# Side work of VectorE, ScalarE and GpSimd moved to other slots of a hand-scheduled attention and FFN block

## The chip, the cores and the metric

The kernel runs on all 8 cores of one Trainium2 chip. Each core computes two of the 16 batch elements, with no communication between the cores. The metric is the device time in microseconds (us) of the slowest core.

## The reference

A gated cross-attention block of width 512 with 16 heads of 32, followed by a feed-forward network (FFN) of width 2048:

```python
x = x + tanh(g_xattn) * local_attention(layernorm(x), ctx, ctx)   # |i - j| <= 128
x = x + tanh(g_ffn) * ffn(layernorm(x), w1, b1, w2, b2)
# ffn: h = relu(x @ w1.T + b1); out = quant16(quant8(h) @ quant8(w2).T + quant16(b2))
```

The sequence has 512 rows in each batch element. Attention is local: a row sees the keys within 128 positions. The inner activations and w2 are rounded to an 8-bit float, the outputs to a 16-bit one; everything else is float32 in the reference.

## The kernel before, in words

**Blocks and slots.** A core's 1024 rows are 8 blocks `n` of 128 rows (four to a batch element). Every engine runs through the same list of slots, `for t in CLOCK` (t from 0 to 185), and at each slot issues whatever falls due there. A slot handles one head: head `h` of block `n` has the number m = 16n + h. Its scores S (queries times keys, L987) are due at slot m; its transposed scores T (L945) at m + 8; the product with the values (PV, L1012) once for a group of four heads, at slots divisible by four; and behind it, for the first 12 groups, the sums of the probabilities by matmuls against ones (L1025, called "ones" here), written to the tile of the next slot. From slot 54 on TensorE (PE) also has eight FFN1 matmuls (L891) or four FFN2 matmuls (L906) in every slot, half of them ahead of the transposes of the block work and half behind. The slots 4 to 39 hold one dummy matmul each (L953, called filler). Behind slot 148 only the FFN is left on PE.

**Two buffers each.** S is written to `s_bank` (two tiles, alternating) and T to `t_bank` (two tiles). PE may write S of slot t only when VectorE (DVE) has taken the row maximum of slot t - 2 (L744, a fused mask, add and minimum); it may write T of slot t only when ScalarE (ACT) has taken the exponential of slot t - 2 (L584, `probs_t`). In addition, T of the first head in a group waits for the rows of maxima that ACT (L588) or, in later blocks, DVE (L749) copies into `queries` at the slot before. For groups 12 to 31, ACT also takes a second exponential of each head for the sums (L595).

**Block work ("side work").** It recurs every 16 slots, and in these words r is the slot modulo 16. Before:
- keys of block n: `k_hi` on ACT (L516) at r = 2, `k_lo` on GpSimd (POOL, L471) at r = 3, transposes `kT` on PE (L846) at r = 8, `packed_k` on DVE (L674) at r = 9, then four DMAs from SyncE (SP, L399) at r = 10;
- queries: `stats1` on DVE (L787 to L792) at r = 5, `norm1` on DVE (L796) at r = 7, `q_hi` on ACT (L614) at r = 8, `q_lo` on POOL (L492) at r = 10, transposes `qT` on PE (L846) at r = 12, `packed_q` on DVE (L680) at r = 13, four DMAs (L409) at r = 14. `Q_LATER` moves the first two of them: block 1 has qT at slot 7, block 2 at slot 20;
- the output of attention: `out_t` on DVE (L692) at r = 13, its transposes on PE (L870) at r = 15, `attn` on DVE (L768) at r = 15, the residual `x1` on DVE (L774) at r = 0;
- the second layer norm: `stats2` on DVE (L696 to L700, three instructions that wait for one another) at r = 1, its power on POOL (L485) at r = 2, `norm2` on DVE (L705) at r = 3, transposes `xT` on PE (L870) at r = 4, ahead of that slot's PV, `xt_hi` on ACT (L607) and `xt_lo` on DVE (L718) at r = 4. The first `stats2` is at slot 33.
- FFN output: `y16` on DVE (L714) and `y` on DVE (L782) at r = 2 and 3, and at r = 6 and 7, of slots 82 and later, every 32 slots.

**w1.** Each of the 16 pieces of w1 is loaded by SP (L421) and split by ACT (`w1_hi`, L601) at slot 8 + 4f and by POOL (`w1_lo`, L505, two halves) at the two slots after it. The four float32 stages borrow `hq` (three of them) and `y16`, so the profile prints these loads as `hq<-in_L_ffn_w` and `y<-in_L_ffn_w`. SP issues the first four loads at slot 0.

**Order within a slot.** Each engine is in order, so where an instruction stands in a slot matters. DVE's order is: packed_k, packed_q, out_t, stats2, norm2, y16, xt_lo, row maximum, attn, x1, y, stats1, norm1:

```python
for n in due(t, STATS2_AT): ...      # L694
for n in due(t, NORM2_AT): ...       # L701
for n in due(t, XT_AT): ...          # L716, xt_lo
if t in S_TILES: ...                 # L728, the row maximum L744
```

Of the kernel before, what the change touches and what calls it, by code (L numbers as in the profile page):

```python
# [18 lines left out]
ALU = mybir.AluOpType  # L19
ACT = mybir.ActivationFunctionType  # L20
F32 = mybir.dt.float32
# [45 lines left out]
XT_AT = NORM2_AT + 1  # L67
QT_AT = -20
STATS1_AT, NORM1_AT, Q_HI_AT, Q_LO_AT = QT_AT - 7, QT_AT - 5, QT_AT - 4, QT_AT - 2
KT_AT = -24  # L70
K_HI_AT, K_LO_AT = KT_AT - 6, KT_AT - 5
Q_LATER = {1: 11, 2: 8}

# [4 lines left out]
FILLED = range(4, 40)  # L78
W1_AT, W1_STEP = 8, 4
W2_AT, W2_STEP = FFN_AT - 4, 2  # L80
# [30 lines left out]
def flamingo_block(nc, x, ctx_in, g_xattn, g_ffn, w1t, b1t, w2t, b2, picks, out):  # L111
# [46 lines left out]
    with ExitStack() as stack:  # L158
# [22 lines left out]
        w1_hi = sb("w1_hi", [P, DC, F], F16)  # L181
        w1_lo = sb("w1_lo", [P, DC, F], BF16)
        w2_q = sb("w2_q", [P, FT, D], F8)
        xt_hi = sb("xt_hi", [P, DC, 2, HALF, P], F16)
# [133 lines left out]
        def w1_stage(f):  # L318
            i = f % W1_STAGES
            quarter = FT // 4  # L320
            buffer = (hq[:, (i + 1) * quarter:(i + 2) * quarter].rearrange("p f s t -> p (f s t)") if i < 3
                      else y16[:].rearrange("p t d -> p (t d)"))
            return buffer.bitcast(F32).rearrange("p (c o) -> p c o", c=DC)

# [43 lines left out]
        def _(sp):  # L368
# [19 lines left out]
            for t in CLOCK:  # L388
# [28 lines left out]
                for f in range(FT):  # L417
                    if t == max(0, W1_AT + W1_STEP * (f - W1_STAGES) + 2):
                        if f >= W1_STAGES:
                            sp.wait_ge(w1_lo_done, 2 * (f - W1_STAGES + 1))  # L420
                        sp.dma_start(w1_stage(f), w1t[f]).then_inc(w1_landed[f % W1_STAGES], 16)  # L421
# [15 lines left out]
        def _(pool):  # L437
# [29 lines left out]
            for t in CLOCK:  # L467
# [32 lines left out]
                for f in range(FT):  # L500
                    for part in range(2):
                        if t == W1_AT + W1_STEP * f + 1 + part:
                            pool.wait_ge(w1_hi_done, f + 1)
                            rows = slice(part * DC // 2, (part + 1) * DC // 2)
                            nc.gpsimd.tensor_tensor(w1_lo[w1_tile(f)][:, rows], w1_stage(f)[:, rows],  # L505
                                                    w1_hi[w1_tile(f)][:, rows], ALU.subtract
                                                    ).then_inc(w1_lo_done, 1)

        @block.scalar
        def _(act):  # L510
# [42 lines left out]
            for t in CLOCK:  # L553

                for s in range(HALVES):
                    for f in range(FT):
                        if t == ffn1_done_at(s, f) + 1:
                            act.wait_ge(ffn1_done, s * FT + f + 1)
                            if s == 0 and f in (FT // 4, FT // 2, 3 * FT // 4):
                                act.wait_ge(w1_lo_done, 2 * (FT - W1_STAGES + 4 * f // FT))  # L560
                            nc.scalar.activation(hq[:, f, s % 2, :], f_bank[(f + 1) % 2][:, 0:HALF * P], ACT.Relu,  # L561
                                                 bias=b1_sb[:, f:f + 1], saturate=False).then_inc(hq_done, 1)
# [35 lines left out]
                for f in range(FT):  # L598
                    if t == W1_AT + W1_STEP * f:
                        act.wait_ge(w1_landed[f % W1_STAGES], 16 * (f // W1_STAGES + 1))  # L600
# [20 lines left out]
        def _(dve):  # L621
# [45 lines left out]
            for t in CLOCK:  # L667
# [25 lines left out]

                for n in due(t, STATS2_AT):  # L694
                    dve.wait_ge(x1_done, n + 1)
                    nc.vector.bn_stats(stats2[:, n, :], x1_of(n)).then_inc(stats2_done, 1)  # L696
                    dve.wait_ge(stats2_done, n + 1)
                    nc.vector.bn_aggr(aggr2[:, n, :], stats2[:, n, :]).then_inc(aggr2_done, 1)
                    dve.wait_ge(aggr2_done, n + 1)
                    nc.vector.tensor_scalar(veps2[:, n:n + 1], aggr2[:, n, 1:2], EPS, None, ALU.add).then_inc(veps2_done, 1)  # L700
                for n in due(t, NORM2_AT):  # L701
                    dve.wait_ge(rstd2_done, n + 1)
                    if n >= 2:
                        dve.wait_ge(xT_done, n - 1)
                    nc.vector.tensor_scalar(norm2[:, n % 2, :], x1_of(n), aggr2[:, n, 0:1],  # L705
                                            rstd2[:, n:n + 1], ALU.subtract, ALU.mult).then_inc(norm2_done, 1)

                for n in range(BLOCKS):
                    if t == ffn2_done_at(n) + 1:
# [4 lines left out]
                        nc.vector.tensor_tensor(y16[:, n % HALF, :], f_bank[(n + 1) % HALF][:], b2_q[:], ALU.add).then_inc(y16_done, 1)  # L714

                for n in due(t, XT_AT):  # L716
                    dve.wait_ge(xt_hi_done, n + 1)
                    nc.vector.tensor_tensor(xt_of(xt_lo, n), m_bank[:].rearrange("p (c t) -> p c t", c=DC),  # L718
                                            xt_of(xt_hi, n), ALU.subtract).then_inc(xt_lo_done, 1)

# [35 lines left out]
                if t in range(K_DIRECT):  # L756
                    k_even_copy(t, SECOND, kT_done, k_even)

                for n in due(t, ATTN_AT):
# [306 lines left out]
```

## Time and profile before

| | us |
|---|---|
| three runs | 245.78, 246.09, 278.41 |
| median | 246.09 |
| the profiled execution, its own time | 246.44 |
| span of its slowest core (core 6), first to last instruction | 244.6 |
| spans of its eight cores | 241.0 to 244.6 |

All rows below come from the profiled execution, and, where nothing else is said, from core 6. A row of the timeline is: start us, duration us, engine, line, operation, output<-inputs, count, and in brackets how long the engine had stood idle ahead of it and what it had waited for. PEld is the weight load that goes ahead of a matmul.

### The profile page before, as it was taken

The numbers are of one execution on the slowest core, as the hardware profiler recorded it, in microseconds if no ns is written. First come the engines' busy times: TensorE is split into PE (matmuls) and PEld (weight loads), VectorE is DVE, ScalarE is ACT, GpSimd is POOL, SyncE is SP. The second block draws the span as 40 slices with busy tenths as digits, with TensorE's granted clock in tenths as the row PEclk, the third lists the DMA queues.
The fourth block names the chain that finished last, engine by engine and source line by source line (L and its number), as shares of the span: only waits on it lengthen the run. The fifth ranks groups of instructions, "written<-read, shape, count | busy, mean of one in ns | idle before, by whom it ended". The sixth has DMA issues, their size and how long they took to land.

```text
span 244.6 us, 6748 instructions; the slowest of 8 cores (241.0 to 244.6 us)
## 1 busy us (share of the span) xinstructions
PE 224.2 (92%) x2576; PEld 170.3 (70%) x2576; DVE 148.1 (61%) x461; ACT 156.7 (64%) x428; POOL 89.8 (37%) x143
## 2 busy tenths in 40 slices
PE   6855989988879999999999999999999999999993
PEld 6823555756658888787567888875788886588851
DVE  2494577788785757687998695569757403700022
ACT  3581877766678877987867889887688641133310
POOL 6321496666738954672512222223121110000000
PEclk9996599999997999999999999999999999999999
DMA  4789546652863674237112300000110000110002
GB/s 129 179 146 231 136 126 181 194 146 77 240 189 102 134 207 127 86 100 180 26 43 82 89 9 3 0 3 0 46 47 1 3 0 3 43 43 3 0 3 86
DMA packets 12192, 21.03 MB, mean 86 GB/s; under 512 B 2240, under 2 KB 2240, under 8 KB 12160
## 3 DMA queue, kind: packets, MB, share of 16 engines
q1 hardware_dynamic: 12160, 20.59, 31.1%
q8 instruction: 21, 0.34, 0.6%
q14 instruction: 11, 0.09, 0.1%
HBM read 13.38 MB, written 2.10 MB: 63 GB/s over the span
## 4 chain that ended last, share of the span: by engine, by line
PE 75%; ACT 7%; DMA 6%; DVE 5%; issue 3%; SPq 3%; ACTq 0%; DVEq 0%
PE f_bank L891 32%; PE f_bank L906 10%; PE o_bank L1012 8%; PE t_bank L945 8%; PE s_bank L987 5%; DMA hq<-in_L_ffn_w 5%; PE t_bank L1025 3%; PE m_bank L870 3%; ACT probs_t L584 2%; PE m_bank L846 2%; DMA ctx_sb<-in_ctx 2%; PE f_bank L953 1%; DVE masked L744 1%; ACT queries L588 1%; PE s_bank L972 1%
## 5 line engine op out<-in xcount | busy, mean ns | idle before, releaser
L744 DVE CUSTOM_DVE_ANT_0 masked<-s_bank,mask 128x256 f32<-128x256 f32 (+1 forms) x128 | 61.7, 488 | 28.4 <-PE s_bank L987 26.0
L584 ACT ACTIVATE probs_t<-t_bank 128x256 f32<-128x256 f32 (+1 forms) x128 | 54.8, 435 | 3.8 <-PE t_bank L945 3.3
L479 POOL TENSOR_SCALAR_AFFINE_SELECT probs_t<-probs_t 128x512 f32<-128x512 f32 x48 | 31.1, 665 | 63.5 <-ACT probs_t L584 63.4
L561 ACT ACTIVATE hq<-f_bank,b_sb 128x256 fp8e4<-128x256 f32 x64 | 30.4, 474 | 37.6 <-PE f_bank L891 37.5
L945 PE MATMUL t_bank<-queries,keys 128*128 128x128 f16 x320 | 40.6, 226 | 5.0 <-ACT queries L588 3.7
L987 PE MATMUL s_bank<-keys,queries 96*128 96x256 f16 (+1 forms) x128 | 40.0, 312 | 5.2 <-DVE nmax L744 2.8
L595 ACT ACTIVATE masked<-masked,nbias 128x256 f32<-128x256 f32 (+1 forms) x80 | 44.2, 553 | 0.2 <-DVE nbias L744 0.2
L945 PEld LDWEIGHTS t_bank<-queries,keys 128*128 128x128 f16 x320 | 25.2, 100 | 22.3 <-ACT probs_t L584 11.6
L891 PE MATMUL f_bank<-xt_hi,w_hi 128*128 128x256 f16 x256 | 38.5, 273 | 0.1
L891 PE MATMUL f_bank<-xt_hi,w_lo 128*128 128x256 f16 x256 | 38.4, 272 | 0.0
L891 PE MATMUL f_bank<-xt_lo,w_hi 128*128 128x256 f16 x256 | 38.4, 272 | 0.0
L906 PE MATMUL f_bank<-w_q,hq 128*128 128x512 fp8e4 x128 | 31.5, 379 | 0.0
L891 PEld LDWEIGHTS f_bank<-xt_hi,w_hi 128*128 128x128 f16 x256 | 24.8, 98 | 4.1 <-DVE xt_lo L718 0.6
L891 PEld LDWEIGHTS f_bank<-xt_lo,w_hi 128*128 128x128 f16 x256 | 24.8, 98 | 3.3 <-issue 0.2
L891 PEld LDWEIGHTS f_bank<-xt_hi,w_lo 128*128 128x128 bf16 x256 | 24.8, 98 | 3.3 <-issue 0.2
L1012 PE MATMUL o_bank<-probs_t,ctx_sb 128*32 128x128 f32 x640 | 24.4, 280 | 0.0
L714 DVE TENSOR_TENSOR y<-f_bank,b_q 128x512 f16<-128x512 f32 x8 | 5.5, 690 | 25.5 <-PE f_bank L906 25.5
L1012 PEld LDWEIGHTS o_bank<-probs_t,ctx_sb 128*32 128x32 f32 x640 | 15.7, 110 | 6.4 <-issue 4.2
L906 PEld LDWEIGHTS f_bank<-w_q,hq 128*128 128x128 fp8e4 x128 | 12.5, 98 | 10.3
L987 PEld LDWEIGHTS s_bank<-keys,queries 96*128 96x128 f16 x128 | 13.3, 104 | 8.7 <-DVE nmax L744 6.0
L505 POOL TENSOR_TENSOR w_lo<-hq,w_hi 128x256 bf16<-128x256 f32 x24 | 16.0, 672 | 5.2 <-ACT w_hi L601 5.2
L595 ACT ACTIVATION_READ_ACCUMULATOR masked<-masked,nbias 128x1 f32 x80 | 16.1, 202 | 0.0
(103 smaller groups left out, 297.5 us busy)
## 6 DMA issues: line engine op xcount, KB each, us to landing
y<-in_L_ffn_w SPq DMA_DIRECT2D x20, 256.0 KB, 3.0
hq<-in_L_ffn_w SPq DMA_DIRECT2D x12, 256.0 KB, 3.5
x<-in_x SPq DMA_DIRECT2D x8, 256.0 KB, 4.4
ctx_sb<-in_ctx SPq DMA_DIRECT2D x8, 256.0 KB, 3.8
out_y<-y SPq DMA_DIRECT2D x8, 256.0 KB, 2.0
queries<-packed_q SPq DMA_DIRECT2D x14, 128.0 KB, 2.6
keys<-packed_k SPq DMA_DIRECT2D x12, 128.0 KB, 2.6
queries<-packed_q SPq DMA_DIRECT2D x14, 64.0 KB, 2.5
```

Source lines behind the costliest of these rows:

```text
L479: nc.gpsimd.affine_select(out=corner, in_=corner, compare_op=ALU.is_ge, fill=0.0, base=0, pattern=[[0, GRP], [-1 if before else 1, P]], ch ...
L505: nc.gpsimd.tensor_tensor(w1_lo[w1_tile(f)][:, rows], w1_stage(f)[:, rows], w1_hi[w1_tile(f)][:, rows], ALU.subtract).then_inc(w1_lo_done, 1)
L561: nc.scalar.activation(hq[:, f, s % 2, :], f_bank[(f + 1) % 2][:, 0:HALF * P], ACT.Relu, bias=b1_sb[:, f:f + 1], saturate=False).then_inc( ...
L584: nc.scalar.activation(probs_t[:, u % PROBS, h % GRP, 0:width * P], tile[:, 0:width * P], ACT.Exp, scale=SCALE).then_inc(expt_done, 1)
L595: nc.scalar.activation(scaled, scaled, ACT.Exp, bias=nbias[:, m:m + 1], scale=-1.0, accum_out=sums[:, n, h:h + 1]).then_inc(exp_done, 1)
L744: nc.vector.tensor_tensor_reduce(masked[:, m % 3, 0:width * P], tile[:, 0:width * P], mask[:, col:col + width * P], scale, BIG, ALU.add, A ...
L870: last = nc.tensor.transpose(m_bank[:, c * P:(c + 1) * P], src[:, c * P:(c + 1) * P], ident[:])
L891: last = nc.tensor.matmul(f_bank[(f + 1) % 2][:, 0:HALF * P], w[:, i % DC, f * P:(f + 1) * P], xt[:, i % DC, s % 2].rearrange("p t c -> p ...
L906: last = nc.tensor.matmul(f_bank[(tb + 1) % 2][:], hq[:, f, s % 2, tb * P:(tb + 1) * P], w2_q[:, f, :], start=(f == 0), stop=(f == FT - 1))
L945: last = nc.tensor.matmul(tile[:, j * P:(j + 1) * P], keys[:, lo + j, place(h), :], queries[:, n % QUERIES, place(h), :], start=True, stop ...
L987: nc.tensor.matmul(tile[:, 0:width * P], queries[0:ROWS, n % QUERIES, place(h), :], keys[0:ROWS, lo:lo + width, place(h), :], start=True, ...
L1012: last = nc.tensor.matmul(o_bank[h4 * DH:(h4 + 1) * DH, g * P:(g + 1) * P], ctx_sb[n // BLK][:, lo + j, at:at + DH], probs_t[:, u % PROBS, ...
```

## The change

It moves work to other slots and, on DVE, to another place within the slot; it computes the same.
- The queries' chain moves from qT at r = 12 to qT at r = 1 of the next sixteen slots: stats1 at r = 10, norm1 at 12, q_hi at 13, q_lo at 14, qT at 1, packed_q at 2, DMAs at 3. Block 1 keeps its slots (but q_lo goes from 5 to 4), block 2 has qT at slot 17 instead of 20.
- k_hi and k_lo go one slot earlier, to r = 1 and 2.
- The w1 conversions start at slot 14 instead of 8: 14, 18, ... 58, then 61, 64, 67, 70. w1_lo's halves are due one and three slots behind w1_hi. The stages get a buffer of their own (`w1_raw`), and ACT's waits for w1_lo in the FFN go.
- On DVE xt_lo, stats2 and norm2 are issued behind the row maximum of their slot instead of ahead of it.

```diff
-QT_AT = -20
-STATS1_AT, NORM1_AT, Q_HI_AT, Q_LO_AT = QT_AT - 7, QT_AT - 5, QT_AT - 4, QT_AT - 2
+QT_AT = -15
+STATS1_AT, NORM1_AT, Q_HI_AT, Q_LO_AT = QT_AT - 7, QT_AT - 5, QT_AT - 4, QT_AT - 3
 KT_AT = -24
-K_HI_AT, K_LO_AT = KT_AT - 6, KT_AT - 5
-Q_LATER = {1: 11, 2: 8}
+K_HI_AT, K_LO_AT = KT_AT - 7, KT_AT - 6
+Q_LATER = {1: 6}
...
-W1_AT, W1_STEP = 8, 4
+W1_AT = [14 + 4 * f - max(0, f - 11) for f in range(16)]
...
+        w1_raw = sb("w1_raw", [P, W1_STAGES, DC * P], F32)
...
         def w1_stage(f):
-            i = f % W1_STAGES
-            quarter = FT // 4
-            buffer = (hq[:, (i + 1) * quarter:(i + 2) * quarter].rearrange("p f s t -> p (f s t)") if i < 3
-                      else y16[:].rearrange("p t d -> p (t d)"))
-            return buffer.bitcast(F32).rearrange("p (c o) -> p c o", c=DC)
+            return w1_raw[:, f % W1_STAGES].rearrange("p (c o) -> p c o", c=DC)
...
-                    if t == max(0, W1_AT + W1_STEP * (f - W1_STAGES) + 2):
+                    if t == (0 if f < W1_STAGES else W1_AT[f - W1_STAGES] + 4):
...
-                        if t == W1_AT + W1_STEP * f + 1 + part:
+                        if t == W1_AT[f] + 1 + 2 * part:
                             pool.wait_ge(w1_hi_done, f + 1)
...
-                            if s == 0 and f in (FT // 4, FT // 2, 3 * FT // 4):
-                                act.wait_ge(w1_lo_done, 2 * (FT - W1_STAGES + 4 * f // FT))
...
-                    if t == W1_AT + W1_STEP * f:
+                    if t == W1_AT[f]:
                         act.wait_ge(w1_landed[f % W1_STAGES], 16 * (f // W1_STAGES + 1))
```

On DVE the three loops over `due(t, XT_AT)`, `due(t, STATS2_AT)` and `due(t, NORM2_AT)` are moved, unchanged and now in this order, from ahead of `if t in S_TILES` to behind `if t in range(K_DIRECT)`, which is behind the row maximum and ahead of attn.

## Rows read from the trace of the kernel before

**Rows 1.** Busy time by stage (us, then each engine's busy time, clock, DMA share, GB/s)

```profile
13.00:31.70 18.70, 13.31 (x91) 7.10 (x93) 12.25 (x46) 10.99 (x21) 6.86 (x10) 0.73 0.70 161
...
49.70:69.50 19.80, 17.35 (x323) 12.85 (x315) 15.50 (x48) 13.94 (x31) 13.50 (x21) 1.00 0.53 155
69.50:78.80 9.30, 7.48 (x118) 5.89 (x107) 6.45 (x24) 7.61 (x23) 5.95 (x10) 0.82 0.47 142
...
117.50:141.80 24.30, 23.89 (x255) 17.16 (x254) 20.77 (x65) 18.91 (x56) 6.61 (x11) 1.00 0.20 56
```

**Rows 2.** Core 6: ACT waits for w1, PE for ACT; its key DMAs

```profile
23.45 2.89 SPq L399 DMA_DIRECT2D keys<-packed_k  x4
...
23.91 0.63 ACT L601 ACTIVATE w_hi<-hq 128x512 f16<-128x512 f32 x1 [5.10 <-DMA hq<-in_L_ffn_w]
...
24.99 0.10 PEld L841 LDWEIGHTS t_bank<-ident,nmax 128*128 128x128 f16 x1 [2.82 <-ACT probs_t L584]
```

**Rows 3.** Spans and clocks of the cores

```profile
core 2: 244.6 us, clock 0.970
...
core 7: 242.6 us, clock 0.982
```

**Rows 4.** Core 0: the key DMAs and slot 16, which waits for them

```profile
23.21 2.59 SPq L399 DMA_DIRECT2D keys<-packed_k  x4
...
27.35 0.32 PE L987 MATMUL s_bank<-keys,queries 96*128 96x384 f16 x1 [1.58 <-DMA keys<-packed_k]
...
27.71 0.56 DVE L744 CUSTOM_DVE_ANT_0 masked<-s_bank,mask 128x384 f32<-128x384 f32 x1 [0.99 <-PE s_bank L987]
```

**Rows 5.** Core 2: its key DMAs and its row maximum of slot 16

```profile
24.98 2.50 SPq L399 DMA_DIRECT2D keys<-packed_k  x4
...
31.60 0.55 DVE L744 CUSTOM_DVE_ANT_0 masked<-s_bank,mask 128x384 f32<-128x384 f32 x1
```

**Rows 6.** Groups of instructions: w1_hi, y16, norm2, packed_q

```profile
L601 ACT ACTIVATE w_hi<-hq 128x512 f16<-128x512 f32 x12 | 7.5, 624 | 5.1 <-DMA hq<-in_L_ffn_w 5.1
...
L714 DVE TENSOR_TENSOR y<-f_bank,b_q 128x512 f16<-128x512 f32 x8 | 5.5, 690 | 25.5 <-PE f_bank L906 25.5
...
L705 DVE TENSOR_SCALAR norm<-x,aggr,rstd 128x512 f32<-128x512 f32 x8 | 5.0, 627 | 0.2
...
L680 DVE COPY packed_q<-m_bank 128x1024 f16<-128x1024 f16 x7 | 4.8, 689 | 3.1 <-PE m_bank L846 3.1
```

**Rows 7.** Chain that ended last, slot 28 (start us, us, what): qT

```profile
44.30 0.45 PE m_bank L846 x8
```

**Rows 8.** Core 6, slot 40: T waits for ACT, S for DVE

```profile
58.26 0.33 PE L945 MATMUL t_bank<-queries,keys 128*128 128x128 f16 x3 [0.36 <-ACT queries L588]
...
58.89 0.34 PE L987 MATMUL s_bank<-keys,queries 96*128 96x384 f16 x1 [0.30 <-DVE nmax L744]
```

**Rows 9.** Core 6, slots 33 to 36

```profile
51.05 0.69 DVE L696 BATCH_NORM_STATS2 stats<-x 128x6 f32<-128x512 f32 x1
51.14 0.33 PE L987 MATMUL s_bank<-keys,queries 96*128 96x384 f16 x1
...
52.07 0.55 DVE L744 CUSTOM_DVE_ANT_0 masked<-s_bank,mask 128x384 f32<-128x384 f32 x1
...
53.02 0.68 DVE L705 TENSOR_SCALAR norm<-x,aggr,rstd 128x512 f32<-128x512 f32 x1
...
53.49 0.33 PE L945 MATMUL t_bank<-queries,keys 128*128 128x128 f16 x3 [0.47 <-ACT queries L588]
...
54.04 0.60 PE L870 MATMUL m_bank<-ident,norm 128*128 128x128 f32 x4
```

**Rows 10.** Core 6, slot 52: T waits for ACT

```profile
73.46 0.33 PE L945 MATMUL t_bank<-queries,keys 128*128 128x128 f16 x3 [0.94 <-ACT queries L588]
```

**Rows 11.** Core 6: S of slot 81 and xT of slot 84

```profile
118.99 0.33 PE L987 MATMUL s_bank<-keys,queries 96*128 96x384 f16 x1
...
123.07 0.61 PE L870 MATMUL m_bank<-ident,norm 128*128 128x128 f32 x4
```

More of the change, by code:

```diff
@@ L692, in _ @@
                     nc.vector.tensor_copy(out_t[:], o_bank[:]).then_inc(out_copied, 1)
[L694 to L706, printed above, removed]
                 for n in range(BLOCKS):
@@ L714, in _ @@
                         nc.vector.tensor_tensor(y16[:, n % HALF, :], f_bank[(n + 1) % HALF][:], b2_q[:], ALU.add).then_inc(y16_done, 1)
[L716 to L719, printed above, removed]
                 for n, g, u in unit(t, NMAX_LAG, BLOCKS):
@@ L757, in _ @@
                     k_even_copy(t, SECOND, kT_done, k_even)
+                for n in due(t, XT_AT):
+                    dve.wait_ge(xt_hi_done, n + 1)
+                    nc.vector.tensor_tensor(xt_of(xt_lo, n), m_bank[:].rearrange("p (c t) -> p c t", c=DC),
+                                            xt_of(xt_hi, n), ALU.subtract).then_inc(xt_lo_done, 1)
+                for n in due(t, STATS2_AT):
+                    dve.wait_ge(x1_done, n + 1)
+                    nc.vector.bn_stats(stats2[:, n, :], x1_of(n)).then_inc(stats2_done, 1)
+                    dve.wait_ge(stats2_done, n + 1)
+                    nc.vector.bn_aggr(aggr2[:, n, :], stats2[:, n, :]).then_inc(aggr2_done, 1)
+                    dve.wait_ge(aggr2_done, n + 1)
+                    nc.vector.tensor_scalar(veps2[:, n:n + 1], aggr2[:, n, 1:2], EPS, None, ALU.add).then_inc(veps2_done, 1)
+                for n in due(t, NORM2_AT):
+                    dve.wait_ge(rstd2_done, n + 1)
+                    if n >= 2:
+                        dve.wait_ge(xT_done, n - 1)
+                    nc.vector.tensor_scalar(norm2[:, n % 2, :], x1_of(n), aggr2[:, n, 0:1],
+                                            rstd2[:, n:n + 1], ALU.subtract, ALU.mult).then_inc(norm2_done, 1)
                 for n in due(t, ATTN_AT):
```

## The prediction

> **What bounds the kernel now.** I read the stages first, then the waits of PE, then the timeline of the stages where PE is idle. From about 78.8 us on the kernel is bound by PE: with attention and the FFN in every slot PE is busy for 23.89 of 24.3 us, while DVE has 20.77 and ACT 18.91 [rows 1]. Nothing that DVE, ACT or POOL does earlier gives time back there; it can only take some. What can be gained lies in the slots ahead of the FFN: in 18.7 us from 13.0 on PE is busy for 13.31 and its clock averages 0.73 of full speed, in 49.7 to 69.5 it is idle for 2.45 us, in 69.5 to 78.8 for 1.82 us at a clock of 0.82 [rows 1].
>
> Two things make that idle time. The first is at slot 8: ACT reaches the first w1 conversion at about 18.8 us and stands for 5.10 us behind the load, with the exponentials of slots 9 and 10 queued behind; PE then waits for ACT for 2.82 us [rows 2]. The second is the pair of buffers. Each fourth slot PE does PV and ones, and ACT and DVE run dry meanwhile. Then PE waits for one of two chains: on ACT sums, exponential, exponential, copy of maxima, and only then T of the next group; on DVE the maxima of two slots and whatever side work stands between them. At slot 40 T waits for ACT and S for DVE, 0.63 us apart [rows 8]. So side work is free on ACT or DVE while PE is in PV, and costs its whole length where it stands in one of these chains. The change has to be judged by where in the group of four slots each piece lands.
>
> **The start.** From slot 14 on, w1 is asked for at 25 us at the earliest (slots 10 to 14 hold at least four exponentials and a copy of maxima), after its data are there at 23.9 [rows 2]. So the stall goes. What is late next is the keys of block 2, wanted by S of slot 16: their DMAs are issued behind `packed_k`, at slots the change leaves alone. On core 0, whose stall was short, slot 16 already waits for them: 1.55 us from the end of the issues (25.80) to S (27.35), 0.36 more to the row maximum (27.71) [rows 4]. Core 6 ends its issues at 26.34 [rows 2]. Core 2, as slow as core 6 with a span of 244.6 [rows 3], ends them at 27.48, so its maximum of slot 16 comes at 27.48 + 1.55 + 0.36 = 29.4 instead of 31.60 [rows 5]: 2.2 us, and its span 242.4. Core 7 has 242.6 as it is [rows 3] and sets the least that the slowest can become unless it gains too. I take 2.1 us. Bounds: nothing (another late transfer takes the place of w1) to 3.6 us (all cores as core 6, whose maximum could come 3.5 us earlier).
>
> **The queries' chain.** qT takes 0.45 us of PE ahead of PV [rows 7], at slots 20, 28 and 44 in front of the FFN. After, it stands behind S of a slot r = 1, where PE waits for ACT anyhow. By itself that gives 3 x 0.45 = 1.35 us. Under the FFN PE is the bound and a transpose costs the same at any slot: nothing. stats1 (about 1.0 us for its three instructions) leaves the DVE chain of slots 5 to 8; at its new place, the end of slot r = 10, the maximum behind it is wanted only after the PV of r = 12, which hides it. The queries are wanted at r = 0, thirteen slots after their DMAs are due; the key DMAs took 4.1 us from the first issue to S (23.21 to 27.35 [rows 4]), under five slots, so no wait is added. q_hi and k_hi now stand at r = 13 and 1, beside PE's PV and ones: free; k_hi leaves ACT's chain.
>
> **w1 on ACT.** Before, a conversion (0.62 us [rows 6]) stood in the slot divisible by four, free beside PV. After, it stands at r = 2, 6, 10 and 14, between the two exponentials of ACT's chain, up to 0.62 us on it. At r = 2 it takes the place of k_hi, as long: no change. At r = 6 T of slot 40 would come 0.5 to 0.6 us later, at 58.8, S at about 59.0 instead of 58.89 [rows 8], as DVE's stats1 had held it up: +0.1. At r = 10 it is paid by the 0.45 of qT: +0.1. At r = 14 PE has its own picks and transposes at slot 15: nothing. So for each 16 slots it takes back what qT gave, but for slot 20: in all -0.3 for slots 16 to 32 and +0.2 for 33 to 48. With none of it hidden it would be 10 x 0.6 - 1.35 = 4.7 us more, with all hidden 1.35 less. Conversions 11 to 15 come later than before, under the FFN, where ACT is some 80% busy: +0.3. FFN1 wants piece 15 at slot 76, w1_lo has it at 73: no wait. The buffer of its own frees a wait in the FFN that had been met long before: nothing.
>
> **DVE behind the row maximum.** Here the change costs. Before, stats2 at r = 1 ran while PE was still in PV and ones: it started at 51.05, ahead of S of slot 33 (51.14 to 51.47), and ended at 52.07, then two maxima took 0.95 (to 53.02), and norm2 0.68 [rows 9]. T of slot 36 waited for ACT [rows 9], not for DVE, and xT stood at 54.04. After, from the end of S at 51.5: maximum 0.48, stats2 1.02, packed_q 0.69 (its new slot is r = 2 [rows 6]), two maxima 0.95, norm2 0.68: 55.3. xT waits for norm2, and PV, ones and all later slots stand behind it in PE's queue: 55.3 - 54.0 = +1.3 us. POOL's k_lo, now at r = 2 ahead of rstd2, is over before stats2 is: free. In slots 49 to 52 the maxima are shorter by some 0.14 each and PE waited 0.47 longer for ACT (0.94 [rows 10] against 0.47 [rows 9]): 1.3 - 0.4 - 0.5 = +0.4. Under the FFN PE itself takes 123.07 - 119.32 = 3.75 us from S of slot 81 to xT of slot 84 [rows 11], and 0.45 more with qT in between. DVE then has three maxima 1.43, stats2 1.02, packed_q 0.69, y16 0.69 [rows 6], the copy of maxima (an estimate: as long as a two-wide maximum and its read) 0.45 and norm2 0.63: 4.9, so +0.7. The like of it at slots 65, 97 and 113 lacks y16 or packed_q or has short maxima: 0, 0 and +0.1. stats1 gone from r = 5 gives 0.4 back. xt_lo behind the maximum waits for ACT less: nothing. The lower bound of this part is 0 (DVE catches up in PE's own waits), the upper 1.3 us at each of three and 0.7 at each of two, 5.3.
>
> norm2 took 0.68 in rows 9 and 0.627 on average [rows 6]. The Trainium skill, "SBUF — State Buffer", section "SBUF: two separate sides", says that VectorE in a two-port mode and GpSimd take a shared port pair in turns, each for a whole instruction; here norm2 at its new place meets the selects and w1_lo of slot 36, and by that rule it could stand for one of them, about 0.65 us more at each block ahead of the FFN (247.6 instead of 246.3). The difference of 0.05 between the two rows shows little of it.
>
> **The sum.** Against the profiled execution (246.44): start -2.1, slots 16 to 32 -0.3, 33 to 48 +0.2, DVE chain +1.3 + 0.4 + 0.7 + 0.1 - 0.4, w1 under the FFN +0.3: +0.2, so 246.6. The median of the runs is 0.35 below the profiled execution: 246.3.
>
> **The rivals.**
> 1. The forecast: the stall at the start goes, and DVE's chain at r = 1 to 4 takes the time back. 246.3, chance 0.50, its own range 244.3 to 248.3.
> 2. Faster: the bursts are smoothed and DVE's new order costs nothing, as PE itself is late by other waits. For it: maxima first lets S of the next slots go sooner, and PE is idle for 4.3 us in two stages [rows 1]; half of that and the 2.1 of the start give 246.1 - 4.2 = 241.9. Against it: stats2 was hidden behind PV, and the timeline shows no wait of S for it. Chance 0.25.
> 3. Slower: PE's waits for norm2 at slots 36 and 52, or for the keys at slot 16, let the clock fall. For it: after the waits of 0.9 us at slot 52 the clock averages 0.82 over 9.3 us [rows 1], which is 3.35 us at 1.2 instead of 2.4 GHz and costs up to 1.7. It decides where such a wait is over 1 us. Two more such falls, and 0.6 for a longer norm2, give 246.3 + 3.4 + 0.6 = 250.3. Against it: PE also had such a fall at slot 52 before, so one is paid already. Chance 0.15.
> 4. The start gains nothing: another transfer is as late (all wait behind the same 16 engines, 70% busy up to 31.7 us [rows 1]). 246.3 + 2.1 = 248.4, chance 0.10.
>
> **How the numbers follow.** 2% of 246.1 is 4.9 us, about what a measurement of this kernel can tell from no change: under 241.2 is faster, over 251.0 slower. Faster comes from a good third of case 2 (0.09) and a tail of case 1 (0.03); slower from 0.4 of case 3 (0.06) and tails of cases 1 and 4 (0.03). The range goes from 241.5, some way into case 2, to 250.0, short of most of case 3.
>
> **What would show it.** Right: no wait of ACT for w1; S of slot 16 waiting for the key DMAs on several cores; slowest core at slot 16 near 29.4; xT of slot 36 waiting for DVE's norm2 and the time from S of slot 33 to xT of slot 36 grown from 2.9 to about 4.2 us; mixed stages as long as before but for slots 81 to 84; ACT's idle time ahead of sums_t smaller. Wrong: xT without a wait for norm2, or slots 33 to 49 in less time than before; a low clock in slots 16 to 50.

## The result and the profile after

The change makes the kernel slower by about 1.4%: 248.85 us (248.51 to 249.28) against 245.94, a ratio of 1.0135, 95% interval 1.0094 to 1.0175. That is inside the 2% within which the prediction called no change, but the interval stands clear of no change: the forecast was 246.3, and the missing 2.5 us have a cause of their own. The ratio compares runs in the fast state alone and so leaves out the 278.41 us of the kernel before, which its median still counts.

The yardstick for all that follows is the start of S of each slot on PE (L987 before, L982 after), read off the timelines of all eight cores. Away from the start and from falls of the clock these times agree between cores, and between kernels that do the same work, mostly to 0.02 us, so a part's effect can be read stage by stage where the whole time scatters by 0.3%. The start does not repeat like that: of the three kernels with the same work up to slot 20 (the changed one and two of the experiments below) the mean of the cores for S of slot 20 is 33.9, 33.6 and 34.6, so one execution tells a change there to about 1 us only. In us, medians over the cores where nothing else is said:

| slots | before | after | forecast of the change | measured |
|---|---|---|---|---|
| S of slot 20, slowest core | 35.10 | 35.54 | -2.1 | +0.4 (mean of the cores +0.5) |
| 20 to 32 | 13.94 | 14.38 | -0.3 | +0.4 |
| 32 to 48 | 19.54 | 21.23 | +1.5 | +1.7 |
| 48 to 56 | 11.68 | 12.22 | +0.4 | +0.5 |
| 56 to 127 | 106.44 | 106.18 | +0.7 | -0.3 |

The measured column adds up to +2.7; the whole times differ by 2.9. The first line alone is off by 2.5 us; the errors of the others are 0.7, 0.2, 0.1 and -1.0 and cancel. The agreement in slots 32 to 48 hides errors of its own, which the experiments show.

Spans of the changed kernel's cores; core 1 is the slowest:

```profile
core 1: 247.6 us, clock 0.972
...
core 3: 244.3 us, clock 0.993
...
core 6: 243.6 us, clock 0.993
```

Its stages (us, busy time of each engine, clock, DMA share, GB/s):

```profile
13.00:31.00 18.00, 12.06 (x72) 6.42 (x75) 12.06 (x46) 11.06 (x21) 6.61 (x9) 0.76 0.72 165
31.00:49.00 18.00, 15.58 (x224) 10.22 (x222) 11.40 (x37) 11.23 (x28) 10.01 (x15) 0.95 0.51 138
49.00:72.70 23.70, 19.56 (x358) 14.42 (x357) 17.93 (x54) 15.72 (x35) 15.75 (x24) 1.00 0.54 141
72.70:80.40 7.70, 5.53 (x85) 4.30 (x77) 5.24 (x17) 5.68 (x16) 6.29 (x9) 0.78 0.61 166
80.40:98.80 18.40, 18.40 (x271) 15.90 (x263) 12.05 (x41) 15.54 (x50) 11.95 (x19) 1.00 0.58 150
```

From 80.4 to 98.8 us PE has no idle time; before, it had 0.4 us in 24.3 under the FFN [rows 1]. Ahead of it PE is idle for 5.9, 2.4, 4.1 and 2.2 us, and the first stage still runs at 0.76 of the full clock, where it was 0.73. What PE waits for between 13 and 98 us, first the changed kernel (core 1), then the one before (core 6):

```profile
PE t_bank L940 <- ACT queries L583: 6.9, 8, 1.6
PE t_bank L940 <- ACT probs_t L579: 2.4, 4, 1.3
PE s_bank L982 <- DVE nmax L720: 2.2, 3, 1.2
```

```profile
PE t_bank L945 <- ACT queries L588: 3.7, 7, 0.9
PE s_bank L987 <- DVE nmax L744: 2.8, 5, 1.2
PE t_bank L841 <- ACT probs_t L584: 2.1, 1, 2.1
```

Waits for ACT's copy of maxima have grown from 3.7 to 6.9 us: ACT's chain is longer. The wait of 2.1 us behind the w1 stall is gone. What came for it stands in the timeline of slots 12 to 16:

```profile
26.48 0.84 DVE L791 TENSOR_SCALAR norm<-x,aggr,rstd 128x512 f32<-128x512 f32 x1
...
27.36 0.63 ACT L609 ACTIVATE q_split<-norm 128x512 f16<-128x512 f32 x1 [1.54 <-DVE norm L791]
...
28.32 0.29 PE L940 MATMUL t_bank<-queries,keys 128*128 128x128 f16 x2 [1.32 <-ACT probs_t L579]
...
29.81 0.37 PE L940 MATMUL t_bank<-queries,keys 128*128 128x128 f16 x2 [0.88 <-ACT queries L583]
...
30.40 0.52 PE L982 MATMUL s_bank<-keys,queries 96*128 96x384 f16 x1
30.97 0.56 DVE L720 CUSTOM_DVE_ANT_0 masked<-s_bank,mask 128x384 f32<-128x384 f32 x1 [1.56 <-PE s_bank L982]
```

q_hi of slot 13 stands in ACT's queue waiting 1.54 us for norm1 of slot 12, the exponential behind it waits with it, and PE for that (1.32 us). The wait of 0.88 us behind it is for ACT's copy of maxima, with the conversion of slot 14 ahead of it in ACT's queue. The row maximum of slot 16 is at 30.97, not at the 29.4 that the prediction gave; and S there takes 0.52 us where it takes 0.32 on core 3, whose clock held: the clock has fallen again. PE does not wait for the key DMAs at slot 16, on this core or on six others; core 3 alone does, for 0.41 us.

From S of slot 33 to xT of slot 36 the time is as forecast. Timeline of core 1, to be read against [rows 9]:

```profile
52.38 0.56 DVE L720 CUSTOM_DVE_ANT_0 masked<-s_bank,mask 128x384 f32<-128x384 f32 x1 [0.20 <-PE s_bank L982]
52.87 0.69 DVE L742 BATCH_NORM_STATS2 stats<-x 128x6 f32<-128x512 f32 x1
...
53.88 0.69 DVE L675 COPY packed_q<-m_bank 128x1024 f16<-128x1024 f16 x1
...
54.49 0.55 DVE L720 CUSTOM_DVE_ANT_0 masked<-s_bank,mask 128x384 f32<-128x384 f32 x1
...
55.11 0.34 PE L982 MATMUL s_bank<-keys,queries 96*128 96x384 f16 x1 [0.20 <-DVE nmax L720]
...
55.44 0.67 DVE L751 TENSOR_SCALAR norm<-x,aggr,rstd 128x512 f32<-128x512 f32 x1
...
56.25 0.63 PE L865 MATMUL m_bank<-ident,norm 128*128 128x128 f32 x4 [0.81 <-DVE norm L751]
```

DVE now works maximum, stats2, packed_q, two maxima, norm2 in a row while PE waits, 0.20 us for the maximum and 0.81 for norm2. From S of slot 33 (52.02) to xT it is 4.2 us, as the prediction said; it was 2.9.

### The profile page after: what moved, and what is told of

It is laid out like the page before. It is cut to its first block, busy times and chain, and to the rows that moved or that the text cites. A ratio compares the mean times of both kernels' runs of the same rounds, so it can differ in the third digit from the quotient of the medians.

```text
span 247.6 us, 6745 instructions; the slowest of 8 cores (243.6 to 247.6 us)
## 1 busy us (share of the span) xinstructions
PE 224.3 (91%) x2576; PEld 169.6 (68%) x2576; DVE 149.3 (60%) x461; ACT 157.4 (64%) x428; POOL 90.9 (37%) x143
## 4 chain that ended last, share of the span: by engine, by line
PE 79%; DVE 8%; ACT 7%; issue 3%; POOL 1%; ACTq 0%; POOLq 0%; DVEq 0%
PE f_bank L886 34%; PE f_bank L901 9%; PE o_bank L1007 9%; PE t_bank L940 8%; PE s_bank L982 5%; PE m_bank L865 3%; PE t_bank L1020 3%; PE f_bank L908 3%; PE m_bank L841 2%; DVE masked L720 2%; ACT queries L583 1%; ACT probs_t L579 1%; PE f_bank L948 1%; ACT w_hi L596 1%; PE s_bank L967 1%
## 5 line engine op out<-in xcount | busy, mean ns | idle before, releaser
L579 ACT ACTIVATE probs_t<-t_bank 128x256 f32<-128x256 f32 (+1 forms) x128 | 55.5, 435 | 7.5 <-PE t_bank L940 6.8
L940 PE MATMUL t_bank<-queries,keys 128*128 128x128 f16 x320 | 39.9, 223 | 9.6 <-ACT queries L583 6.9
L940 PEld LDWEIGHTS t_bank<-queries,keys 128*128 128x128 f16 x320 | 24.7, 99 | 26.9 <-ACT probs_t L579 16.9
L982 PE MATMUL s_bank<-keys,queries 96*128 96x256 f16 (+1 forms) x128 | 39.5, 308 | 3.9 <-DVE nmax L720 2.2
L901 PE MATMUL f_bank<-w_q,hq 128*128 128x512 fp8e4 x128 | 31.5, 379 | 0.0
L1007 PE MATMUL o_bank<-probs_t,ctx_sb 128*32 128x128 f32 x640 | 25.2, 286 | 0.0
L502 POOL TENSOR_TENSOR w_lo<-w_raw,w_hi 128x256 bf16<-128x256 f32 x32 | 22.3, 700 | 7.2 <-ACT w_hi L596 7.2
L982 PEld LDWEIGHTS s_bank<-keys,queries 96*128 96x128 f16 x128 | 13.0, 102 | 6.7 <-DVE nmax L720 4.7
```

Source lines behind the costliest of these rows:

```text
L579: nc.scalar.activation(probs_t[:, u % PROBS, h % GRP, 0:width * P], tile[:, 0:width * P], ACT.Exp, scale=SCALE).then_inc(expt_done, 1)
L901: last = nc.tensor.matmul(f_bank[(tb + 1) % 2][:], hq[:, f, s % 2, tb * P:(tb + 1) * P], w2_q[:, f, :], start=(f == 0), stop=(f == FT - 1))
L940: last = nc.tensor.matmul(tile[:, j * P:(j + 1) * P], keys[:, lo + j, place(h), :], queries[:, n % QUERIES, place(h), :], start=True, stop ...
L982: nc.tensor.matmul(tile[:, 0:width * P], queries[0:ROWS, n % QUERIES, place(h), :], keys[0:ROWS, lo:lo + width, place(h), :], start=True, ...
L1007: last = nc.tensor.matmul(o_bank[h4 * DH:(h4 + 1) * DH, g * P:(g + 1) * P], ctx_sb[n // BLK][:, lo + j, at:at + DH], probs_t[:, u % PROBS, ...
```

## The experiments

"Without 48 to 56" below is the time from S of slot 20 to S of slot 127 less slots 48 to 56, where some cores have a fall of the clock and some have not: 139.9 us before, 141.8 in the changed kernel. Each ratio is against the kernel before, run on the same chip.

**One part alone on the kernel before**

DVE's order, with stats2, norm2 and xt_lo put from ahead of the row maximum to behind it:

```diff
-                for n in due(t, STATS2_AT): ...
-                for n in due(t, NORM2_AT): ...
-                for n in due(t, XT_AT): ...
+                for n in due(t, XT_AT): ...
+                for n in due(t, STATS2_AT): ...
+                for n in due(t, NORM2_AT): ...
```

> The kernel before with DVE's order alone changed: xt_lo, stats2 and norm2 behind the row maximum. My theory (stats2 at r = 1 was hidden behind PV and now stands in the chain of DVE): without packed_q in that chain xT of slot 36 waits until about 0.6 us later than before, a little at slot 84 (y16 stands there), nothing at slots 17 to 32. From S of slot 16 to S of slot 127 the time grows from 155.6 to 156.2 to 156.8 us; the whole +0.6 to +1.2 us. Rival A (this order is harmless, the loss is w1 or the queries): under +0.3. Rival B (this order is the whole loss): +3 us or more.

Ratio 1.0017 (0.9993 to 1.0041). Without 48 to 56 it is 140.8: +0.9. Slots 36 to 40 take 5.78 instead of 5.02 and 32 to 36 are unchanged, so it is xT that is late; 64 to 80 give 0.3 back. The stages are as the theory had it; the whole, 246.61 us beside 246.09 on that chip, grew a little less than the least expected (0.6), and its interval takes in no change.

The queries' slots:

```diff
-QT_AT = -20
-STATS1_AT, NORM1_AT, Q_HI_AT, Q_LO_AT = QT_AT - 7, QT_AT - 5, QT_AT - 4, QT_AT - 2
+QT_AT = -15
+STATS1_AT, NORM1_AT, Q_HI_AT, Q_LO_AT = QT_AT - 7, QT_AT - 5, QT_AT - 4, QT_AT - 3
-Q_LATER = {1: 11, 2: 8}
+Q_LATER = {1: 6}
```

> The kernel before with the queries' slots alone changed. My theory: qT leaves PE's chain ahead of PV at slots 20, 28 and 44 (0.45 us each), but at r = 13 q_hi on ACT waits for norm1 of r = 12 and holds up ACT's sums and exponentials, 0.5 us at slots 29 and 45; packed_q at r = 2 stands between two maxima. From S 16 to S 127: -0.5 to +0.3 us against 155.6. The stall on w1 stays, so the whole is within 0.5 us of before. Rival (queries are the larger part of the loss, by packed_q in DVE's chain and q_hi's wait): +1.5 us or more.

Ratio 0.9968 (0.9934 to 1.0002). Without 48 to 56: 138.6, -1.3 us. Slots 20 to 24 take 3.66 instead of 4.53 (qT and stats1 both gone from it), 28 to 32 take 0.2 more, 36 to 40 0.5 more, and 56 to 127 gain 0.8, which the prediction had at 0.4. By the stages this part is a gain, though the interval of the whole just takes in no change; it gains more than the expectation allowed, and the rival falls. Yet xT of slot 36 is late here too, with DVE's order as it was: 3.83 us from S of slot 33, against 2.90, and PE waits for norm2 there.

w1's slots and buffer:

```diff
-W1_AT, W1_STEP = 8, 4
+W1_AT = [14 + 4 * f - max(0, f - 11) for f in range(16)]
+        w1_raw = sb("w1_raw", [P, W1_STAGES, DC * P], F32)
...
```

The slots of the loads and of w1_lo and ACT's waits go with them, as in the change.

> The kernel before with w1's slots and buffer alone as in the change. My theory: the stall at slot 8 goes (S of slot 16 of the slowest core 1.5 to 2.2 us earlier), but a conversion of 0.52 us stands between ACT's exponentials at r = 2, 6, 10, 14, now beside k_hi at r = 2 too: 0.5 us for each of slots 18, 26, 34, 42 and a little at the others, so S 16 to S 127 grows by 1.5 to 2.5 us, and the whole is within 1 us of before. Rival (a conversion there is hidden; the loss is DVE's): S 16 to S 127 as before and the whole 1.5 to 2.2 us faster.

Ratio 1.0102 (1.0045 to 1.0159): the part that makes the kernel slower. Without 48 to 56: 141.8, +1.9 us, and slots 16 to 20 take 4.59 instead of 4.08 even where the clock holds. It is spread over the groups of four slots ahead of the FFN: 24 to 28 +0.50, 32 to 36 +0.52, 40 to 48 +0.50. The stages go the way of the theory, and further (S of slot 16 to S of slot 127 +2.9); that the whole would be within 1 us of before was wrong, as the start did not pay for them. The cause is seen at slot 27, where PE takes T of the first head of a group: before, with w1 alone as changed, and in the changed kernel with w1 one slot later (an experiment below), core 1 each:

```profile
41.52 0.33 PE L945 MATMUL t_bank<-queries,keys 128*128 128x128 f16 x3 [0.36 <-ACT queries L588]
```

```profile
41.81 0.33 PE L940 MATMUL t_bank<-queries,keys 128*128 128x128 f16 x3 [0.88 <-ACT queries L583]
```

```profile
41.73 0.33 PE L940 MATMUL t_bank<-queries,keys 128*128 128x128 f16 x3 [0.37 <-ACT queries L583]
```

The wait for ACT's copy of maxima grows by 0.52 us and goes back. So the conversion of 0.63 us is on PE's path nearly in full wherever DVE's chain or PE's own work isn't longer.

w1 four slots later, at the old place in the group:

```diff
-W1_AT, W1_STEP = 8, 4
+W1_AT = [12 + 4 * f for f in range(16)]
```

> The kernel before with w1 from slot 12 on at every fourth slot (12 + 4f, halves of w1_lo one and two slots behind as before, own buffer). A conversion thus stands where it stood, beside PE's PV, but four slots later. My theory: S of slot 16 of the slowest core comes 1.5 to 2.2 us earlier, S 16 to S 127 stays at 155.6 +-0.3: 1.3 to 2.2 us faster than before as a whole. Rival (the start is bound by DMAs or by the low clock anyway): under 0.5 us faster.

Ratio 0.9993 (0.9964 to 1.0022). Without 48 to 56: 139.92, nothing changed, as expected. But the start gives nothing either; the 1.3 to 2.2 us did not come, and the rival holds. This is what the prediction missed: seven cores do not wait for w1 any more and one for 0.2 us, and S of slot 20 comes at 33.4 on the mean of the cores (33.3 before), 35.5 on the slowest (35.1). All eight cores now wait for the key DMAs at slot 16, for 0.5 to 2.0 us. Two of them, core 7 and then core 2:

```profile
28.48 0.32 PE L982 MATMUL s_bank<-keys,queries 96*128 96x384 f16 x1 [0.87 <-DMA keys<-packed_k]
```

```profile
29.58 0.48 PE L982 MATMUL s_bank<-keys,queries 96*128 96x384 f16 x1 [1.98 <-DMA keys<-packed_k]
```

and the stage behind it, again core 7 and core 2:

```profile
30.00:34.00 4.00, 3.22 (x52) 2.19 (x53) 2.69 (x9) 3.11 (x8) 3.84 (x5) 1.00 0.63 206
```

```profile
30.00:34.00 4.00, 4.00 (x44) 2.61 (x44) 1.14 (x4) 1.63 (x5) 1.93 (x3) 0.50 0.66 205
```

After a wait of 1.98 us core 2 was granted 0.50 of the clock, after 0.87 us core 7 the whole of it; slots 16 to 20 take 5.9 us on the one and 4.1 on the other. Three cores fell so, after waits of 1.3 to 2.0 us. But the length of the wait does not decide it: cores 1 and 3 waited 1.65 and 1.62 us and kept the clock, and so did core 6 of the run before this one, with 2.00 us. Its S of slot 16 and the stage behind it:

```profile
29.09 0.32 PE L982 MATMUL s_bank<-keys,queries 96*128 96x384 f16 x1 [2.00 <-DMA keys<-packed_k]
```

```profile
29.00:33.00 4.00, 2.98 (x46) 1.82 (x46) 2.18 (x8) 2.27 (x7) 1.94 (x3) 1.00 0.62 194
```

**One part taken out of the changed kernel**

w1 at slots divisible by four:

```diff
-W1_AT = [14 + 4 * f - max(0, f - 11) for f in range(16)]
+W1_AT = [12 + 4 * f for f in range(16)]
...
-                        if t == W1_AT[f] + 1 + 2 * part:
+                        if t == W1_AT[f] + 1 + part:
```

> The changed kernel with w1 put back to slots divisible by four (12 + 4f, halves of w1_lo one and two slots behind); all else as changed. The first four runs say that w1 at r = 2, 6, 10, 14 cost 2.4 us between S of slot 16 and of slot 127. Theory: the losses add up, so S 20 to S 127 without 48 to 56 (141.8 us in the changed kernel, 139.9 before) falls to 139.5, that is -1.3 for the queries, +0.9 for DVE's order against before; the whole 1.5 to 2.5 us faster than the changed kernel, so about 246.0 to 247.0 and within 0.5% of before. Rival (in the changed kernel w1 is hidden behind DVE's chain, which is the later one): stays over 141, no faster than the changed kernel.

Ratio 1.0034 (1.0004 to 1.0064), 1.0% below the changed kernel's. Without 48 to 56: 139.9, so w1's place is worth 1.9 us here as it was on the kernel before. It is 0.4 more than the expected 139.5: the other two parts together cost more than each alone. At slot 15 PE's wait for the copy of maxima falls from 0.88 to 0.36 us: the conversion of slot 14 also cost 0.5 us ahead of slot 16.

DVE's old order, the three ahead of the row maximum again:

```diff
+                for n in due(t, STATS2_AT): ...
+                for n in due(t, NORM2_AT): ...
+                for n in due(t, XT_AT): ...
...
-                for n in due(t, XT_AT): ...
-                for n in due(t, STATS2_AT): ...
-                for n in due(t, NORM2_AT): ...
```

> The changed kernel with DVE's order of before (stats2, norm2, xt_lo ahead of the row maximum). Theory: xT of slot 36 no longer waits for norm2: S 36 to S 40 falls from 6.07 to about 5.1 to 5.5 us (packed_q still stands at r = 2), slots 80 to 96 and 112 to 127 by 0.2 us each; 141.8 falls to about 140.9 for S 20 to S 127 without 48 to 56, and the whole is about 1 us faster than the changed kernel. Rival (DVE's order is the main loss of the change): over 2.5 us faster, as fast as before.

Ratio 1.0040 (0.9999 to 1.0081). Without 48 to 56: 140.6, that is 1.2 us less than the changed kernel, 0.3 more than the order cost alone. But it is not where it was expected: slots 36 to 40 take 5.87 us, not 5.1 to 5.5, and xT of slot 36 still waits for norm2, 3.86 us behind S of slot 33. Slots 32 to 48 give back 0.4 us in all, slots 56 to 127 give 0.8. In slots 48 to 56 it takes 10.8 us on every core, instead of 12.2 on seven of eight: in the changed kernel these have a fall of the clock there, in this one none has.

Both together:

```diff
-W1_AT = [14 + 4 * f - max(0, f - 11) for f in range(16)]
+W1_AT = [12 + 4 * f for f in range(16)]
...
+                for n in due(t, STATS2_AT): ...
+                for n in due(t, NORM2_AT): ...
+                for n in due(t, XT_AT): ...
...
-                for n in due(t, XT_AT): ...
-                for n in due(t, STATS2_AT): ...
-                for n in due(t, NORM2_AT): ...
```

> The changed kernel with both put back: what stays of the change is the queries' chain, k_hi and k_lo a slot earlier, and w1 four slots later in a buffer of its own. Theory: the queries alone gave -1.3 us for S 20 to S 127 without 48 to 56, and w1 at 12 nothing: 138.6, and the whole 0.4 to 0.6% faster than before (244.6 to 245.2). Slot 16 still waits for the key DMAs on most cores. Rival (q_hi's wait at r = 13 takes back what the queries gave once w1 is not in the way): 139.5 or more.

Ratio 0.9956 (0.9923 to 0.9989): what is left of the change is a gain. 138.7 without 48 to 56, as the theory had it. k_hi and k_lo a slot earlier were not tried alone, but they are in this kernel, which differs by 0.1 us from the 138.6 of the queries alone. Slots 32 to 48 take 20.1 us, 0.5 more than before, and xT of slot 36 comes 4.24 us behind S of slot 33, as late as in the changed kernel.

**Which slot of the group**

```diff
-W1_AT = [14 + 4 * f - max(0, f - 11) for f in range(16)]
+W1_AT = [15 + 4 * f - max(0, f - 12) for f in range(16)]
...
-                        if t == W1_AT[f] + 1 + 2 * part:
+                        if t == W1_AT[f] + 1 + part:
```

> The changed kernel with w1 one slot later, at r = 3, 7, 11, 15 (15 + 4f, from the fourteenth every third slot). In that slot ACT's order is exponential, copy of maxima, then the conversion, so the copy that T of the next slot waits for is ahead of it and the conversion falls beside PV. Theory (what costs is the place between the two exponentials ahead of that copy, and no other): S 20 to S 127 without 48 to 56 falls from 141.80 to 139.9, as with w1 at 12 + 4f. Rival (only slots divisible by four are free, or what counts is which slots w1_lo and the selects share on POOL): 141 or more.

Without 48 to 56: 140.0 (141.6 on three cores whose clock falls at slots 36 to 40). One slot later nearly all of the loss of 1.9 us is gone. It is the place between ACT's two exponentials, ahead of the copy that T of the next group waits for. The edit moves w1_lo on POOL too; that the loss is ACT's is shown by PE's wait for the copy at slot 27, which goes from 0.88 to 0.37 us. The whole, ratio 1.0041 (1.0012 to 1.0069), is that with w1 at slot 12 (1.0034).

**Which of DVE's three**

```diff
+                for n in due(t, STATS2_AT): ...
...
-                for n in due(t, STATS2_AT): ...
```

> The changed kernel with stats2 alone put back ahead of the row maximum; norm2 and xt_lo stay behind it. Theory (stats2 was hidden behind PV, the other two hardly matter): S 20 to S 127 without 48 to 56 falls from 141.80 to 140.7 at most, nearly all that the old order gave (140.60), and S 36 to S 40 from 6.07 to about 5.9. Rival (norm2 behind the maximum makes xT late): under 0.4 us of the 1.2.

Ratio 1.0072 (1.0035 to 1.0109). Without 48 to 56: 141.2. stats2 is worth 0.6 of the 1.2 us, not nearly all: the expectation missed. Slots 36 to 40 gain only 0.1, slots 32 to 36 0.2. norm2 (or xt_lo, which this doesn't separate) behind the maximum costs the other half, most of it under the FFN: 80 to 96 takes 24.19 here and 23.82 with the old order.

**The start**

Six more fillers at slot 16, on the kernel with both put back:

```diff
-                    nc.tensor.matmul(f_bank[1][:], ident16[:], ...)
+                    for _ in range(7 if t == 16 else 1):
+                        nc.tensor.matmul(f_bank[1][:], ident16[:], ...)
```

> The kernel with w1 at 12 + 4f and DVE's old order, and six more dummy matmuls of 0.21 us on PE at slot 16, ahead of the S that waits for the keys. Theory (the wait for the keys lets the clock fall, and that is what slots 16 to 20 cost): the fillers lie in the wait, S of slot 16 no more than 0.5 us later, and S 16 to S 20 is 4.1 us on all eight cores instead of 4.1 to 6.4: slowest core 1 us faster. Rival (the clock falls for the idle time before slot 16, at slots 1 to 8, whatever stands at 16): 5 us or more on most cores, and the whole 0.5 us slower.

Slots 16 to 20 take 4.06 us (4.41 at most) instead of 5.38 (6.35 at most). Core 4, 29 to 33 us, first without the fillers, then with them:

```profile
29.00:33.00 4.00, 3.52 (x40) 2.29 (x41) 0.63 (x3) 1.37 (x5) 2.77 (x4) 0.50 0.43 131
```

```profile
29.00:33.00 4.00, 4.00 (x58) 2.41 (x56) 1.99 (x6) 1.89 (x6) 2.52 (x4) 1.00 0.64 131
```

But this does not show that the wait for the keys is what lets the clock fall. On five cores the clock holds with the fillers; on the other three it is low from about 28 us, as in most cores of the kernel without them, and the fillers themselves lie in the low stretch. On core 0 the seven of slot 16 take 3.19 us, and S of slot 16 starts as the clock comes back:

```profile
28.00:31.50 3.50, 3.50 (x10) 1.19 (x10) 0.07 (x2) 1.54 (x4) 3.48 (x5) 0.51 0.51 170
```

There slots 16 to 20 are short only because they start later. The clock of core 4 had also gone another way earlier in the two executions (low from 14.9 us without the fillers, from 19.2 with them), so the pair of rows is no clean comparison; core 7 with the fillers, low from 14.9 like core 4 without, fell again at 28.5. And without the fillers the clock falls on six cores, on five of them before any wait for the keys; what stands ahead of it there is the wait of 1.1 to 1.3 us for the exponential behind q_hi. S of slot 16 comes 1.4 us later (30.3 on the median core against 28.9), more than the 0.5 expected; what the fillers save they take. Ratio 0.9981 (0.9945 to 1.0017), no gain over 0.9956.

The first loads of w1 behind the key DMAs, conversions from slot 16:

```diff
-                    if t == (0 if f < W1_STAGES else W1_AT[f - W1_STAGES] + 3):
+                    if t == (11 if f < W1_STAGES else W1_AT[f - W1_STAGES] + 3):
...
-W1_AT = [12 + 4 * f for f in range(16)]
+W1_AT = [16 + 4 * f - max(0, f - 11) for f in range(16)]
```

> As the kernel with both put back, but the first four loads of w1 are issued at slot 11, behind the key DMAs, and the conversions start at slot 16 (16 + 4f, every third slot from the thirteenth). Theory to be tested: the key DMAs that slot 16 waits for are late because the w1 loads are ahead of them in SP's queue and on the same 16 engines; with those gone the keys land earlier, slot 16 starts 1 to 2 us earlier and the clock does not fall there; 243.5 to 244.5. Rival (the keys are late by their own chain: q_lo on POOL, two copies on DVE, eight issues of 0.6 us on SP): slot 16 no more than 0.3 us earlier, and conversions at slot 16 may now wait for w1.

Ratio 0.9925 (0.9896 to 0.9955), 0.3% under the kernel with both put back, with intervals that overlap. S of slot 16 comes 0.5 us earlier, less than the theory's 1 to 2 us, and the next run, with the same work up to there, does not repeat it (28.8 us on the median core against 28.9). The keys are out of the way: two cores wait for them at slot 16, for 0.3 and 0.5 us, where six did. What is left on all eight is the wait of 1.3 us behind q_hi. The clock still falls around slot 16 on six cores, and ACT now waits 0.8 to 2.9 us for w1 there.

Conversions from slot 20:

```diff
-W1_AT = [16 + 4 * f - max(0, f - 11) for f in range(16)]
+W1_AT = [20 + 4 * f - max(0, f - 7) for f in range(16)]
```

> As the kernel whose first w1 loads go behind the key DMAs, but with the conversions from slot 20 on (every fourth slot to 48, then every third to 72). Theory: the waits of 0.8 to 2.9 us for w1 at slot 16 go; S 16 to S 20 is 4.1 us where the clock holds; from slot 51 on some conversions stand at r = 2, 6, 10 or 14, under the FFN, where PE is the bound: +0.2 us. Against the kernel with loads behind the keys 0.5 to 1 us faster, about 243.5 to 244. Rival (twelve slots from 51 on hold ACT's work too tightly): S 48 to S 80 longer by 0.5 us or more, no faster.

Ratio 0.9926 (0.9900 to 0.9952), 244.5 us beside 247.07 for the kernel before on that chip. No core waits for w1, slots 16 to 20 take 4.06 us on five cores, and the tighter conversions under the FFN cost nothing (138.73). Against the run before it this is no further gain, where 0.5 to 1 us was expected: its slowest S of slot 20 is at 35.7. These two are the fastest versions, both 0.7% below the kernel before and 2% below the changed one.

## Why the prediction was right and where it failed

**The whole** is within 2%, as forecast, and within the range, but not within what the sum had worked out: it said +0.2 us, and the measured change is +2.9. Of its signs of being wrong one came: a low clock in slots 16 to 20, on six of the eight cores.

**The step that failed is "The start": -2.1 us, measured +0.4 to +0.5.** The prediction asked what is late next behind the w1 stall, found the key DMAs, and priced S of slot 16 by their landing. (Over the three kernels with the start of the changed one and the two with the start of before the mean of the cores for S of slot 20 is 34.0 against 33.4, so it is no accident of one execution that nothing was gained.) Three things were left out. First, the cores differ in their stall (1.5 to 5.1 us before), so the median core had little to gain: its S of slot 16 is at 29.05 before and after. Second, in the changed kernel seven cores never wait for the keys. q_hi behind norm1 (1.54 us of ACT) and the conversion of slot 14 (0.5 us of PE's wait) stand ahead of them, two places that the prediction priced at nothing. "q_hi at r = 13 is free" looked at PE's PV only, not at the DVE instruction that q_hi waits for, one slot earlier. Slots 28 to 32 show the same with the queries alone (+0.2). Third, the clock: slots 16 to 20 take 5.1 to 5.2 us on six cores and 4.08 on two, where all eight took 4.1 to 4.2 before. All eight have the same waits ahead of it, 1.32 and 0.88 us, so these go with the fall but do not settle it; what does stays open. With w1 at 12, where the wait for the keys is reached on every core, three of eight fall. The rival "the start gains nothing" had the right outcome for another reason, not a late transfer, and was given 0.10. The rival "slower" named falls of the clock, but after waits for the keys or for norm2: a fall behind the keys is not there, but seven cores have one near slot 52 and the eighth has one near slot 36.

**The queries' chain** was right in sign, a gain of 1.3 us where the forecast had 1.35 ahead of the FFN and 0.4 under it, but the places were others. In slots 20 to 32 it gives 0.65, in 32 to 48 it costs 0.15 instead of giving 0.45, and under the FFN it gives 0.8, where stats1 at r = 5 had been in the way.

**w1 on ACT** had the right mechanism. Its terms, without the gain of the queries that they were netted with, come to some 1.5 us; measured 1.9 beyond slot 20, twice, on either kernel. The 0.5 of slots 16 to 20 with w1 alone, where k_hi stands at r = 2 as well, is not in the changed kernel: the two cores whose clock holds take 4.08 there. The bound "none of it hidden" was too far, the choice a little low: r = 6 costs 0.5 in the changed kernel where the prediction had 0.1. In slots 24 to 28, where it was +0.1 after netting, the changed kernel takes 0.8 more. Some 0.3 us of that also stands there with w1 at 15 and with the loads behind the keys, and the latter gives it back in slots 28 to 32; its cause stays open.

**DVE behind the row maximum** was mis-sized at slot 36, and that 4.2 us from S to xT came out to a tenth is in part luck. The queries' move, which puts packed_q at r = 2, makes xT late as well: 3.83 us with the queries alone, 3.64 with the order alone, and 4.24 with DVE's old order and w1 at 12. Putting the old order back into the changed kernel gives 0.4 us in slots 32 to 48, where the forecast had 1.3. So the +1.7 of these slots is not the forecast's +1.5: w1's place is 0.8 of it (21.2 against 20.4), the order 0.4, and what is left of the change 0.5. Under the FFN the order costs 0.8 (forecast 0.8), and in slots 48 to 56 up to 1.4 (forecast 0.4), by a fall of the clock that the changed kernel with the old order does not have. That stats2 is the cause was only half right; norm2, or xt_lo, behind the maximum costs as much.

**The shared ports.** norm2 at its new place took 0.67 us at slot 35 and 0.90 at slot 51; before, it took 0.68 and 0.55. By the rule of the Trainium skill ("SBUF — State Buffer", section "SBUF: two separate sides") it could have stood 0.65 us at each block; in the first of these rows it didn't, in the second the difference is half of that, and the result does not turn on it.

## What to carry to other kernels

In a pipeline of slots with two buffers, side work has a price by its place within the group, not by the busy share of its engine: here 0.63 us on ACT cost 0 at two places of the four slots and about 0.5 in three or four of the groups ahead of the FFN at a third. Put it where the bound engine does its long step (PV), and look not only at what waits for it but at what it waits for itself, as everything behind it in its queue waits too. When a stall is taken away, price the next wait on every core, and with the clock that it leaves. Prices of parts do not simply add: the order alone cost 0.9 us, in the changed kernel 1.2, and slots 32 to 48 came out as forecast from parts that were not.

## What the runs showed of the hardware

- Between slot 20 and slot 127 the stages of cores whose clock does not fall agree mostly to 0.02 us, and w1's place has the same effect on either kernel (1.90 us twice). Nearly all the scatter of the whole time comes from the start and from falls of the clock.
- With w1 at 12 a wait of 1.98 us at slot 16 was followed by 4 us at 0.50 of the clock (1.2 GHz), one of 0.87 us by none. The Trainium skill says in "TensorE: Matmul & The Clock Gate", section "Part 1: The HAM clock gate", that activity releases the throttle and idleness brings it back; this pair agrees. But a wait of 2.00 us on another core left the clock at 1.00, and behind the same waits of 1.32 and 0.88 us six cores of the changed kernel fell and two did not. Six matmuls whose results nobody reads, put into the wait, went with 2.4 GHz on five cores; on three the clock was at 0.51 to 0.58 between 28.0 and 31.5 us in spite of them.
